# The second layer's residual addition on GpSimd, with a new sequence of steps on all engines

## The chip, the cores and the metric

One core of a Trainium2 chip runs the whole kernel. Times are device microseconds of one launch; a few runs of each kernel are timed, and the median counts. One more execution was recorded by the profiler, and the rows further down come from it. TensorE (PE; its weight loads are PEld) multiplies matrices into PSUM, VectorE (DVE) and ScalarE (ACT) work on SBUF and PSUM, GpSimd (POOL) on SBUF alone, and SyncE (SP) starts most transfers. Each engine works through its own list of instructions in order and waits for semaphores that others raise.

## The reference

Two layers follow each other on 2048 tokens (32 sequences of 64) of width 256. The first is a decoder block with two experts, chosen by token type; the second mixes in the encoder's 128-wide memory through a gate.

```python
vm = expert_mask(token_type_ids)                  # which expert a token takes
x = rms_norm(h, ln_in_w)
q, k, v = split(where(vm, x @ v_qkv, x @ l_qkv))  # 16 heads of 16
ctx = sdpa(rotary(q), rotary(k), v, causal=True)
h = h + where(vm, ctx @ v_dense, ctx @ l_dense)
cctx = sdpa(rms_norm(h, ln_post_cross_w) @ cq_w, ck, cv)   # ck, cv from encoder_outputs @ ckv_w
h = h + cctx @ cdense_w
mi = rms_norm(h, ln_post_attn_w)
h = h + where(vm, (silu(mi @ v_gate) * (mi @ v_up)) @ v_down, (silu(mi @ l_gate) * (mi @ l_up)) @ l_down)
# second layer
memory_proj = memory @ W_mem.T
attn = softmax(h @ memory_proj.T / sqrt(256))
memory_context = attn @ memory_proj
gate = sigmoid(concat(h, memory_context) @ W_gate + b_gate)
fused = h + gate * memory_context
out = fused * rsqrt(mean(fused ** 2) + 1e-6) * norm_w
```

## The kernel before

The tokens form 16 tiles of 128 rows, and two tiles make a group. The kernel has no loop on the chip: every engine has a hand-written list of steps, `ORDER`, in stages W0 to W7, MID and L1, and `run` issues them one after the other. An entry such as `score:4` is the step `score` of tile 4 on that engine; a step of the same name on another engine is its part of the same work. A stage's name orders the text only: an engine that is done with its W3 list goes on with W4.

**The q stage (W0 and W1).** Tokens are sorted by expert, so that a tile needs the weights of one expert. The places come from `rank` to `rank6` on VectorE. Tiles 0 to 3 are taken unsorted with both experts; the other twelve are scattered to DRAM by GpSimd (`x_sort`), read back by SyncE (`q_in`), transposed (`q_T`), multiplied (`q_qk` for q and k, `q_v` for v), scaled (`q_out`) and stored (`q_st`). GpSimd gathers them again in token order (`get`, only after every `q_st`). A float32 weight is used as a rounded part and a residual, made by ScalarE and VectorE in `wsplit` after its load `load_w`. `load_wa` and `load_wb` load the small weights, `masks` makes the causal and block masks, `table` the rotary table.

**Attention of a tile.** `rope` (VectorE three products and k's sum, GpSimd q's sum), `qkT`, `score_a` and `score` (TensorE), `score` (VectorE a maximum and a subtraction for each half, ScalarE the exponential), `probT`, `pv`, `ctxT`, `dense`; then cross attention: `h1T`, `cproj`, `cscore_a`, `cscore`, `cprobT`, `cpv`, `cctxT`, `cdense`. The result is scattered by expert (`sort`).

**Expert layer of a sorted tile.** `m_in` (which waits for the sorted rows and, for the first three tiles, for the last weight residual), `m_sq`, `miT`, `gu0`, `gu1`, `gu2` (gate and up in three column chunks, the last the shortest), `hT0`, `hT1`, `down`, `m_out`. From W2 on these steps lie between those of attention, one pair of tiles with two sorted tiles, W2 to W7; MID holds the last five sorted tiles.

**Second layer (L1), a tile i.** GpSimd gathers its rows (`h3_in`). TensorE and ScalarE: `h3T`, `mscore`, `attnT`, `mctx`, `gate`, for tiles 8 to 15 also `hw`; VectorE takes the maximum, the normalisation and the bias sum in between. VectorE's `fuse` (L1290 to L1296) makes (tanh + 1) times the context and adds the residual row `h3[i]`; ScalarE's `fuse` (L927) squares and sums it, GpSimd's `fuse` (L1414 to L1419) takes the power -1/2 in two small instructions, VectorE's `fin` (L1298) multiplies by it and by `w_norm`, and SyncE's `store` writes the tile. A bank or buffer `u` serves tile u and tile u + 8; the later tile waits in `h3T` for `gm_ready` and in VectorE's `gate` for `ss4` of the earlier one.

## Time and profile before

| | |
|---|---|
| median of 3 runs | 465.54 us (464.41 to 465.74) |
| the profiled execution | 464.0 us |
| its span, first to last instruction | 461.9 us |
| busy: TensorE, VectorE, ScalarE, GpSimd | 409.3, 355.3, 245.9, 128.6 us |
| mean granted clock of TensorE | 0.986 |

The page gives each engine's busy time over the whole span. Because the stages have different limits, it is read together with stretches of the span: a line of such a view names the stretch and its length, then the busy time of PE, PEld, DVE, ACT and POOL with the number of instructions, then the clock that TensorE was granted (1.00 is full speed), the mean busy share of the transfer engines and GB/s. A line of the timeline names the start, the duration, the engine, the program line, the operation, output<-input, the shape and how many instructions it merges, and in brackets how long the engine had been idle before it and what ended that.

### The profile page before, as it was taken

To read this page: it belongs to the slowest core of one execution; us is meant where nothing else is said; L and a number is where in the kernel's file an instruction comes from. 1 tells how busy PE (TensorE), PEld (TensorE's weight loads), DVE (VectorE), ACT (ScalarE), POOL (GpSimd) and SP (SyncE) were. 2 spreads that over 40 slices of the span, in tenths; PEclk is the share of its full clock that TensorE was granted. 3 is DMA by queue.
4 is the path that set the end of the run, shared out by engine and by line. 5 is a ranking of instruction groups with operands and counts; after the bars stand their busy time and mean duration, and the time that the engine had idled before them with its cause. 6 is when DMAs were issued, how large, how long until landed. Compare 5 with 4: busy or idle time off the path is not lost. (4 is left out here: it accounts for less than half of the span.)

```text
span 461.9 us, 10884 instructions
## 1 busy us (share of the span) xinstructions
PE 409.3 (89%) x3844; PEld 327.4 (71%) x3844; DVE 355.3 (77%) x810; ACT 245.9 (53%) x707; POOL 128.6 (28%) x246
## 2 busy tenths in 40 slices
PE   3797889998798999899999989989999899799992
PEld 2666667785577778678677867967868688687871
DVE  6889899876885898799699699779967465145785
ACT  4334578775364555555574554564554344365662
POOL 5255124032322140232213123043011300346242
PEclk9999999999999999999999999999999999989997
DMA  7913445754302220103111221021400200222022
GB/s 216 338 36 104 141 150 187 251 193 143 115 25 62 77 78 27 35 13 101 39 47 58 59 70 47 13 81 29 156 13 13 65 28 2 68 70 70 23 81 91
DMA packets 27603, 39.44 MB, mean 85 GB/s; under 512 B 4001, under 2 KB 21665, under 8 KB 27553
## 3 DMA queue, kind: packets, MB, share of 16 engines
q1 hardware_dynamic: 24416, 28.24, 19.2%
q0 software_dynamic: 3136, 10.52, 7.4%
q8 instruction: 33, 0.54, 0.5%
q14 instruction: 18, 0.14, 0.1%
HBM read 25.12 MB, written 13.63 MB: 84 GB/s over the span
## 5 line engine op out<-in xcount | busy, mean ns | idle before, releaser
L1164 DVE TENSOR_REDUCE mx<-xyz 128x8 f32<-128x512 f32 x64 | 43.7, 683 | 7.5 <-PE xyz L1521 7.4
L1166 DVE TENSOR_TENSOR E<-xyz,mx 128x512 f32<-128x512 f32 x64 | 44.3, 692 | 2.2
L1550 PE MATMUL xyz<-cst,E 128*128 128x128 f32 x256 | 36.7, 279 | 9.4 <-ACT E L837 7.2
L873 ACT ACTIVATE th<-b_ps,mrh 128x256 f32<-128x256 f32 (+1 forms) x45 | 20.1, 449 | 38.6 <-PE b_ps L1680 35.5
L1550 PEld LDWEIGHTS xyz<-cst,E 128*128 128x128 f32 x256 | 28.3, 140 | 17.5 <-ACT E L837 12.0
L1677 PE MATMUL b_ps<-w_gu_hi,ms_hi 128*128 (+2 forms) x90 | 36.4, 405 | 2.1 <-DVE hid L1250 1.6
L1521 PE MATMUL xyz<-kT,qT 32*64 32x128 f32 (+1 forms) x768 | 34.8, 319 | 1.1
L1564 PEld LDWEIGHTS xyz<-vb,kT 128*64 128x64 f32 x1024 | 31.6, 138 | 4.9 <-issue 4.4
L1564 PE MATMUL xyz<-vb,kT 128*64 128x18 f32 (+1 forms) x1024 | 33.2, 218 | 1.3 <-DVE kT L1174 0.4
L261 POOL TENSOR_TENSOR qk<-E 128x256 f32<-128x256 f32 x16 | 14.3, 891 | 70.6 <-DVE E L1146 70.5
L1677 PE MATMUL b_ps<-w_gu_lo,ms_hi 128*128 (+2 forms) x90 | 33.3, 371 | 0.0
L1521 PEld LDWEIGHTS xyz<-kT,qT 32*64 32x64 f32 x768 | 19.0, 132 | 14.1 <-PE xyz L1521 6.0
L1389 POOL TENSOR_TENSOR mvar<-mss,pow_eps 128x1 f32<-128x1 f32 x17 | 3.2, 190 | 91.3 <-ACT m_sqr L853 85.9
L1429 PE MATMUL b_ps<-w_qkv_hi,xs_hi 128*128 (+2 forms) x68 | 25.0, 367 | 3.9 <-DVE xs_lo L1105 2.3
L819 ACT ACTIVATE vb<-xyz 64x64 f32<-64x64 f32 x64 | 14.3, 224 | 23.6 <-DVE kT L267 22.5
L1429 PE MATMUL b_ps<-w_down_hi,hidT_hi 128*128 (+1 forms) x90 | 26.6, 296 | 0.2 <-DVE hidT_lo L1260 0.2
L1242 DVE SCALAR_TENSOR_TENSOR th<-th,b_ps 128x256 f32<-128x256 f32 (+1 forms) x45 | 17.4, 387 | 11.3 <-ACT th L873 11.2
L1680 PE MATMUL b_ps<-w_gu_hi,ms_lo 128*128 (+2 forms) x90 | 26.0, 370 | 0.0
L804 ACT ACTIVATE E<-E 128x512 f32<-128x512 f32 x32 | 19.8, 627 | 10.9 <-DVE E L1166 10.9
L1431 PE MATMUL b_ps<-w_down_hi,hidT_lo 128*128 (+1 forms) x90 | 25.2, 279 | 0.0
L1430 PE MATMUL b_ps<-w_down_lo,hidT_hi 128*128 (+1 forms) x90 | 25.2, 279 | 0.0
L837 ACT ACTIVATE E<-E,rstd 128x512 f32<-128x512 f32 x32 | 22.0, 716 | 5.7 <-DVE E L1166 5.3
(347 smaller groups left out, 1188.5 us busy)
## 6 DMA issues: line engine op xcount, KB each, us to landing
qkv_rows<-qrow SPq DMA_DIRECT2D x13, 384.0 KB, 2.8
xm<-h_rows SPq DMA_DIRECT2D x17, 128.0 KB, 2.1
h_rows<-xm SPq DMA_DIRECT2D x17, 128.0 KB, 2.0
x_sb<-in_x_dram SPq DMA_DIRECT2D x8, 256.0 KB, 3.1
out_dram<-over_gu_lo SPq DMA_DIRECT2D x16, 128.0 KB, 1.8
xq<-x_rows SPq DMA_DIRECT2D x13, 128.0 KB, 2.5
over_gu_hi<-in_x_dram SPq DMA_DIRECT2D x3, 512.0 KB, 8.1
ctxT_a<-in_ctxT_dram SPq DMA_DIRECT2D x8, 128.0 KB, 3.2
```

The source lines that it names most:

```text
L837: act.activation(E[t][:, b * 512:(b + 1) * 512], E[t][:, b * 512:(b + 1) * 512], ACT.Exp, scale=rstd[:, 1, t:t + 1]).then_inc(S["cexp"], 1)
L873: act.activation(th[i % 2][:, 0:w], m_banks(m)[j % 2][:, 0:w], ACT.Tanh, scale=mrh[:, m % 2:m % 2 + 1]).then_inc(S["th_ready"], 1)
L1164: dve.tensor_reduce(mx[:, t, heads], s, AX.X, ALU.max).then_inc(max_ready, 1)
L1166: dve.tensor_tensor(E[t][:, b * 512:(b + 1) * 512].rearrange("p (h k) -> p h k", k=SEQ), s, mx[:, t, heads].unsqueeze(2).to_broadcast([P, ...
L1429: pe.matmul(o, sh, mh, start=start, stop=False)
L1430: pe.matmul(o, sh, ml, start=False, stop=False)
L1431: return pe.matmul(o, sl, mh, start=False, stop=stop)
L1521: last = pe.matmul(xy[t][q, hp, o:o + w], qT[t][rows, c, q], kT[t][rows, (2 * c + b) * w:(2 * c + b + 1) * w], start=not masked, stop=True ...
L1550: last = pe.transpose(xy[t][:, a // 4, (a % 4) * P:(a % 4 + 1) * P], E[t][:, a * P:(a + 1) * P], ident)
L1564: last = pe.matmul(yz[t][q, a, 0:2 * (hd + 1)], pT[t][:, k, q], vb[t][:, b, a, :, HD - hd:HD + 1], start=True, stop=True)
L1677: pe.matmul(o, ms[m % 2][0][:, c, :], weights(s, c), start=(c == 0 and s == 0), stop=False)
L1680: last = pe.matmul(o, ms[m % 2][1][:, c, :], weights(0, c), start=False, stop=(c == HC - 1))
```

## The change

VectorE's `fuse` keeps the product and loses the addition of the residual row. A new step `join` on GpSimd waits for the product (`gm_ready`), adds z and `h3[i]` in the same shape and raises `fused_ready`, for which ScalarE's square waits as before. All five lists of `ORDER` are written anew, for every stage, with the same steps otherwise. Among the moves: in W0 ScalarE does `q_out:0` ahead of `wsplit:4`, VectorE does `pos` first and `rank2` and `table` ahead of `wsplit:1`, SyncE issues `load_wa` ahead of `load_w:1` and `load_wb` in W0, not W1; at the end of W1 TensorE does `q_v:20` and `q_qk:20` ahead of `cproj:3`, VectorE `q_out:20` ahead of `cscore:2`, and `miT:0` comes ahead of `cctxT:3`; in the middle pairs TensorE does `probT` and `cprobT` of the first tile ahead of `gu2` and `cscore` of the first tile ahead of `cscore_a` of the second.

```diff
@@ ORDER, W0 @@
         sp="""
-            load_types:0 load_rk:0 load_id:0 q_in:0 load_ln:0 load_w:0 load_w:1 q_in:1 load_w:2 load_w:3
-            load_xs:1 q_in:2 load_zero:0 load_xs:2 load_xs:3 load_cst:0 load_w:4 load_ca:0 load_w:5 q_in:3 load_wa:0 load_w:7 load_w:6
-            q_in:4 q_in:5 q_in:6 load_w:9 load_x:0""",
+            load_types:0 load_ln:0 q_in:0 load_rk:0 q_in:1 load_w:0 load_id:0 load_wa:0 load_w:1 load_w:2
+            load_w:3 load_zero:0 load_xs:1 load_w:4 q_in:2 load_w:5 load_w:7 q_in:3 load_ca:0 load_wb:0
+            load_cst:0 load_xs:2 load_xs:3 q_in:4 load_w:6 q_in:5 q_in:6 q_in:7""",
         act="""
-            q_sq:0 wsplit:0 q_T:0 q_sq:1 wsplit:1 wsplit:2 wsplit:3 wsplit:4 q_T:1 q_T:2 wsplit:5 q_out:0 rope:0
-            q_sq:2 q_out:2 qkT:0 qkT:1 q_out:4 score:0 score:1 probT:0 probT:1 q_T:3 rope:1 q_sq:3 q_out:6 ctxT:0
-            q_sq:4 q_T:4 ctxT:1 q_sq:5 q_out:8 q_T:5 h1T:0 wsplit:6 h1T:1 dense:0 dense:1 cproj:0 cproj:1 q_sq:6
-            q_sq:7 q_T:6 q_out:9 cscore:0 q_T:7 cscore:1 cprobT:0 q_out:10 wsplit:7 wsplit:8 wsplit:9 cprobT:1
-            q_sq:8 q_sq:9 q_T:8 rope:2 cctxT:0 q_out:11 cctxT:1""",
+            q_sq:0 q_sq:1 q_T:0 wsplit:0 wsplit:1 q_T:1 wsplit:2 wsplit:3 q_out:0 q_T:2 q_out:2 q_sq:2 q_sq:3
+            wsplit:4 rope:0 qkT:0 qkT:1 q_out:4 score:0 wsplit:5 probT:0 score:1 probT:1 q_T:3 rope:1 q_out:6
+            ctxT:0 q_sq:4 q_T:4 ctxT:1 q_out:8 q_T:5 q_sq:5 wsplit:6 q_sq:6 h1T:0 h1T:1 dense:0 dense:1
+            cproj:0 cproj:1 q_T:6 q_sq:7 q_sq:8 cscore:0 q_out:9 wsplit:7 q_T:7 q_sq:9 cscore:1 q_out:10
+            cprobT:0 wsplit:8 cprobT:1 q_out:11 q_T:8 rope:2 cctxT:0 wsplit:9 cctxT:1""",
         dve="""
-            route_t:0 rank:0 q_T:0 wsplit:0 wsplit:1 rank2:0 wsplit:2 wsplit:3 rank3:0 q_out:0 q_T:1 pos:0 masks:0
-            q_out:1 table:0 rope:0 q_T:2 q_out:2 q_out:3 rope:1 qkT:0 qkT:1 q_out:4 score:0 score:1 q_out:5 probT:0
-            probT:1 q_T:3 pv:0 rank4:0 wsplit:4 pv:1 wsplit:5 q_out:6 ctxT:0 q_out:7 q_T:4 ctxT:1 q_out:8 rank5:0
-            q_T:5 dense:0 dense:1 q_out:9 rank6:0 q_T:6 cscore:0 q_out:10 cscore:1 q_T:7 cprobT:0 rope:2 rope:3
-            q_out:11 cprobT:1 cpv:0 q_T:8 wsplit:6 cpv:1 q_out:12 wsplit:7 wsplit:8 cdense:0 cdense:1""",
+            route_t:0 pos:0 rank:0 wsplit:0 q_T:0 rank2:0 table:0 wsplit:1 wsplit:2 wsplit:3 q_out:0 q_T:1
+            rank3:0 q_out:1 q_out:2 rope:0 q_T:2 q_out:3 rope:1 masks:0 qkT:0 qkT:1 q_out:4 score:0 score:1
+            q_out:5 probT:0 probT:1 q_T:3 rank4:0 pv:0 wsplit:4 q_out:6 ctxT:0 pv:1 q_out:7 wsplit:5 q_T:4
+            ctxT:1 q_out:8 rank5:0 q_T:5 dense:0 dense:1 q_out:9 rank6:0 q_T:6 cscore:0 q_out:10 cscore:1
+            cprobT:0 q_T:7 rope:2 rope:3 q_out:11 cprobT:1 cpv:0 q_T:8 wsplit:6 cpv:1 q_out:12 wsplit:7
+            cdense:0 qkT:2 q_T:9""",
         pe="""
-            rank:0 q_T:0 q_T:1 q_v:0 q_qk:0 q_v:1 q_T:2 q_qk:1 q_qk:2 table:0 q_v:2 q_v:3 q_qk:3 q_qk:4 q_v:4
-            qkT:0 qkT:1 score_a:0 score_a:1 score:0 score:1 q_v:5 q_qk:5 probT:0 probT:1 q_T:3 pv:0 q_qk:6 pv:1
-            ctxT:0 q_v:6 q_qk:7 q_v:7 ctxT:1 q_T:4 q_v:8 q_qk:8 q_T:5 dense:0 dense:1 q_v:9 h1T:0 h1T:1 cproj:0
-            cproj:1 q_T:6 cscore_a:0 cscore_a:1 cscore:0 cscore:1 q_qk:9 q_v:10 q_T:7 cprobT:0 q_qk:10 q_v:11
-            cprobT:1 cpv:0 q_qk:11 q_T:8 cpv:1 cctxT:0 q_v:12 qkT:2 cctxT:1 cdense:0""",
+            rank:0 q_T:0 q_T:1 table:0 q_v:0 q_qk:0 q_qk:1 q_v:1 q_v:2 q_qk:2 q_T:2 q_qk:3 q_v:3 q_qk:4 q_v:4
+            qkT:0 qkT:1 score_a:0 score:0 score_a:1 q_v:5 score:1 q_qk:5 probT:0 probT:1 q_T:3 pv:0 q_v:6 pv:1
+            q_qk:6 ctxT:0 q_qk:7 q_v:7 q_T:4 ctxT:1 q_v:8 q_qk:8 q_T:5 dense:0 dense:1 q_v:9 h1T:0 h1T:1
+            cproj:0 cproj:1 q_T:6 cscore_a:0 cscore_a:1 cscore:0 cscore:1 q_v:10 q_qk:9 cprobT:0 q_T:7 q_qk:10
+            cprobT:1 q_v:11 q_qk:11 cpv:0 q_T:8 cpv:1 cctxT:0 q_v:12 qkT:2 cctxT:1 cdense:0""",
...
@@ ORDER, W1: the end of VectorE and of TensorE @@
         dve="""
...
-            q_out:17 q_T:14 dense:2 dense:3 wsplit:15 q_out:18 q_T:15 q_out:19 wsplit:16 wsplit:17 q_T:16 cscore:2
-            q_out:20 cscore:3 cprobT:2 cprobT:3 wsplit:18 wsplit:19 cpv:2 cpv:3""",
...
+            ctxT:3 q_out:17 q_T:14 wsplit:13 q_out:18 q_T:15 q_out:19 wsplit:14 dense:3 q_T:16 wsplit:15
+            wsplit:16 wsplit:17 q_out:20 cscore:2 cscore:3 cprobT:2 cprobT:3 wsplit:18 wsplit:19 cpv:2 cpv:3""",
         pe="""
...
-            cscore_a:2 q_T:16 cscore_a:3 cscore:2 cscore:3 q_v:20 q_qk:20 cprobT:2 cprobT:3 cpv:2 cpv:3 fold:0
-            cctxT:2 cctxT:3 cdense:2""",
...
+            cscore:2 q_T:16 q_qk:19 q_v:20 h1T:3 q_qk:20 cproj:3 cscore_a:3 cscore:3 fold:0 cprobT:2 cprobT:3
+            cpv:2 cpv:3 cctxT:2 miT:0 cctxT:3""",
...
@@ ORDER, W5, one pair of the middle: TensorE @@
         pe="""
-            miT:6 cdense:9 qkT:11 score_a:10 score:10 gu0:6 score_a:11 score:11 gu1:6 gu2:6 probT:10 probT:11
-            hT0:6 pv:10 pv:11 hT1:6 ctxT:10 ctxT:11 down:6 dense:10 dense:11 h1T:10 miT:7 cproj:10 h1T:11 gu0:7
-            cproj:11 cscore_a:10 cscore_a:11 cscore:10 cscore:11 gu1:7 gu2:7 cprobT:10 cprobT:11 hT0:7 hT1:7
-            cpv:10 cpv:11 down:7 cctxT:10 cctxT:11""",
+            cdense:8 cdense:9 qkT:11 score_a:10 score:10 gu0:6 score_a:11 score:11 gu1:6 probT:10 gu2:6
+            probT:11 hT0:6 pv:10 pv:11 hT1:6 ctxT:10 down:6 miT:7 ctxT:11 dense:10 dense:11 h1T:10 gu0:7
+            cproj:10 h1T:11 cscore_a:10 cscore:10 cproj:11 cscore_a:11 cscore:11 gu1:7 cprobT:10 gu2:7
+            cprobT:11 hT0:7 cpv:10 hT1:7 cpv:11 down:7 cctxT:10 miT:8""",
...
@@ ORDER, L1 @@
         act="""
-            h3T:0 h3T:1 mem:6 mscore:0 h3T:2 mscore:1 attnT:0 h3T:3 attnT:1 mctx:0 h3T:4 mem:7 mscore:2 mscore:3
-            mctx:1 h3T:5 gate:0 attnT:2 attnT:3 gate:1 h3T:6 mscore:4 h3T:7 mscore:5 h3T:8 mctx:2 mscore:6
-            mscore:7 mctx:3 attnT:4 attnT:5 hw:8 fuse:0 mctx:4 gate:2 h3T:9 mscore:8 fuse:1 attnT:6 attnT:7 fuse:2
-            mctx:5 mctx:6 mctx:7 h3T:10 gate:3 gate:4 gate:5 gate:6 h3T:11 gate:7 attnT:8 h3T:12 h3T:13 h3T:14
-            hw:9 hw:10 hw:11 hw:12 h3T:15 mscore:9 fuse:3 hw:13 fuse:4 mctx:8 hw:14 mscore:10 hw:15 mscore:11
-            mscore:12 mscore:13 attnT:9 attnT:10 attnT:11 fuse:5 mctx:9 mscore:14 mscore:15 fuse:6 attnT:12
-            attnT:13 mctx:10 gate:8 gate:9 mctx:11 fuse:7 attnT:14 attnT:15 fuse:8 fuse:9 mctx:12 mctx:13 gate:10
-            gate:11 mctx:14 mctx:15 fuse:10 fuse:11 gate:12 gate:13 gate:14 fuse:12 fuse:13 gate:15 fuse:14
-            fuse:15""",
+            mem:6 h3T:0 mscore:0 h3T:1 h3T:2 attnT:0 mctx:0 mscore:1 mscore:2 h3T:3 attnT:1 attnT:2 mctx:1
+            gate:0 h3T:4 mem:7 mctx:2 h3T:5 mscore:3 h3T:6 h3T:7 mscore:4 attnT:3 mscore:5 mctx:3 gate:1 h3T:8
+            attnT:4 attnT:5 h3T:9 mscore:6 mscore:7 gate:2 mctx:4 gate:3 mctx:5 hw:8 fuse:0 attnT:6 mctx:6
+            fuse:1 fuse:2 mscore:8 h3T:10 gate:4 hw:9 attnT:7 h3T:11 gate:5 gate:6 hw:10 mctx:7 mscore:9
+            mscore:10 hw:11 fuse:3 h3T:12 h3T:13 h3T:14 attnT:8 attnT:9 gate:7 mscore:11 hw:12 fuse:4 hw:13
+            hw:14 h3T:15 mctx:8 mctx:9 mscore:12 mscore:13 fuse:5 attnT:10 attnT:11 mscore:14 fuse:6 mctx:10
+            hw:15 gate:8 attnT:12 gate:9 mscore:15 mctx:11 fuse:7 fuse:8 gate:10 mctx:12 fuse:9 gate:11
+            attnT:13 attnT:14 mctx:13 gate:12 fuse:10 mctx:14 attnT:15 fuse:11 gate:13 mctx:15 fuse:12 gate:14
+            fuse:13 gate:15 fuse:14 fuse:15""",
         dve="""
-            mscore:0 mscore:1 attnT:0 attnT:1 mscore:2 mscore:3 attnT:2 gate:0 attnT:3 fuse:0 gate:1 mscore:4
-            mscore:5 mscore:6 mscore:7 attnT:4 attnT:5 attnT:6 attnT:7 gate:2 fuse:1 mscore:8 fuse:2 gate:3 fin:0
-            attnT:8 fuse:3 gate:4 fuse:4 gate:5 gate:6 fuse:5 fuse:6 gate:7 fuse:7 mscore:9 mscore:10 attnT:9
-            mscore:11 mscore:12 mscore:13 attnT:10 attnT:11 attnT:12 fin:1 attnT:13 fin:2 fin:3 mscore:14
-            mscore:15 gate:8 attnT:14 attnT:15 gate:9 fin:4 fin:5 fuse:8 fuse:9 gate:10 gate:11 fin:6 fin:7
-            fuse:10 fuse:11 gate:12 fin:8 fin:9 gate:13 fuse:12 fuse:13 gate:14 fin:10 fin:11 gate:15 fuse:14
-            fuse:15 fin:12 fin:13 fin:14 fin:15""",
+            mscore:0 attnT:0 mscore:1 mscore:2 attnT:1 attnT:2 gate:0 fuse:0 mscore:3 attnT:3 mscore:4
+            mscore:5 gate:1 attnT:4 fuse:1 attnT:5 mscore:6 gate:2 mscore:7 attnT:6 attnT:7 gate:3 fuse:2
+            gate:4 mscore:8 fuse:3 fin:0 gate:5 gate:6 fuse:4 fuse:5 mscore:9 mscore:10 attnT:8 fuse:6 attnT:9
+            attnT:10 gate:7 mscore:11 fuse:7 attnT:11 mscore:12 mscore:13 attnT:12 fin:1 mscore:14 fin:2 fin:3
+            fin:4 attnT:13 gate:8 fin:5 attnT:14 gate:9 mscore:15 fuse:8 fuse:9 fin:6 gate:10 attnT:15 fuse:10
+            gate:11 fuse:11 gate:12 fuse:12 fin:7 fin:8 gate:13 fuse:13 fin:9 gate:14 fuse:14 gate:15 fin:10
+            fuse:15 fin:11 fin:12 fin:13 fin:14 fin:15""",
         pool="""
-            h3_in:0 h3_in:1 h3_in:2 h3_in:3 h3_in:4 h3_in:5 h3_in:6 h3_in:7 h3_in:8 h3_in:11 h3_in:12 h3_in:9
-            h3_in:10 h3_in:13 fuse:0 fuse:1 h3_in:14 h3_in:15 fuse:2 fuse:3 fuse:4 fuse:5 fuse:6 fuse:7 fuse:8
-            fuse:9 fuse:10 fuse:11 fuse:12 fuse:13 fuse:14 fuse:15""",
+            h3_in:0 h3_in:1 h3_in:2 h3_in:3 h3_in:4 h3_in:5 h3_in:6 h3_in:7 h3_in:8 h3_in:9 h3_in:10 h3_in:11
+            join:0 join:1 join:2 h3_in:12 fuse:0 fuse:1 h3_in:13 h3_in:14 h3_in:15 join:3 join:4 join:5 fuse:2
+            join:6 join:7 fuse:3 fuse:4 fuse:5 fuse:6 join:8 join:9 fuse:7 fuse:8 join:10 fuse:9 join:11
+            join:12 fuse:10 fuse:11 join:13 fuse:12 join:14 fuse:13 join:15 fuse:14 fuse:15""",
         pe="""
-            h3T:0 h3T:1 mscore:0 mscore:1 h3T:2 attnT:0 h3T:3 mscore:2 attnT:1 mctx:0 mscore:3 h3T:4 mctx:1 gate:0
-            h3T:5 gate:1 attnT:2 attnT:3 h3T:6 h3T:7 mscore:4 mscore:5 h3T:8 mscore:6 mctx:2 mscore:7 hw:8 mctx:3
...
+            h3T:0 mscore:0 h3T:1 h3T:2 attnT:0 mscore:1 mctx:0 mscore:2 h3T:3 gate:0 attnT:1 attnT:2 h3T:4
+            mscore:3 mctx:1 mctx:2 h3T:5 h3T:6 gate:1 h3T:7 mscore:4 mscore:5 attnT:3 mscore:6 mscore:7 mctx:3
...
@@ VectorE @@
@@ -1292,8 +1296,6 @@
         dve.wait_ge(S["tz_ready"], tl(n, t))
         dve.scalar_tensor_tensor(out=z[u], in0=z[u], scalar=1.0, in1=L[u][:, 0:H],
                                  op0=ALU.add, op1=ALU.mult).then_inc(S["gm_ready"], 1)
-        dve.wait_ge(S["gm_ready"], tl(n, t))
-        dve.tensor_tensor(h3[i], z[u], h3[i], ALU.add).then_inc(S["fused_ready"], 1)
...
@@ GpSimd @@
+    def join(n, t):
+        i, (u, turn) = index(n, t), late_set(n, t)
+        pool.wait_ge(S["gm_ready"], tl(n, t))
+        pool.tensor_tensor(h3[i], z[u], h3[i], ALU.add).then_inc(S["fused_ready"], 1)
+
...
-    run("pool", pool, dict(x_sort=x_sort, q_sq=q_sq, get=get, rope=rope_add, dense=dense, sort=sort, m_sq=m_sq, h3_in=h3_in, fuse=fuse))
+    run("pool", pool, dict(x_sort=x_sort, q_sq=q_sq, get=get, rope=rope_add, dense=dense, sort=sort, m_sq=m_sq, h3_in=h3_in, join=join, fuse=fuse))
```

## Rows read from the trace of the kernel before

**Rows 1.** The page: busy us, share and instructions of each engine, and one costly group.
```profile
PE 409.3 (89%) x3844; PEld 327.4 (71%) x3844; DVE 355.3 (77%) x810; ACT 245.9 (53%) x707; POOL 128.6 (28%) x246
...
L1164 DVE TENSOR_REDUCE mx<-xyz 128x8 f32<-128x512 f32 x64 | 43.7, 683 | 7.5 <-PE xyz L1521 7.4
```
**Rows 2.** Stretches: length, busy us (instructions) per engine, TensorE's granted clock, DMA share, GB/s.
```profile
0.00:66.00 66.00, 48.65 (x385) 37.53 (x386) 56.31 (x136) 30.12 (x76) 26.48 (x57) 1.00 0.50 158
200.00:236.00 36.00, 34.09 (x336) 26.94 (x336) 30.28 (x67) 20.47 (x57) 9.18 (x16) 1.00 0.21 64
399.00:462.00 63.00, 50.90 (x286) 39.48 (x283) 35.65 (x112) 33.66 (x140) 27.79 (x48) 0.92 0.22 67
```
**Rows 3.** Timeline of the end: start, us, engine, line, tiles, [idle before].
```profile
450.28 1.03 PE L1781 MATMUL b_ps<-w_gate,over_att 128*128 128x256 f32 x4
...
452.00 1.03 PE L1781 MATMUL b_ps<-w_gate,over_att 128*128 128x256 f32 x4
...
453.27 0.19 POOL L1417 TENSOR_TENSOR var<-ss,pow_eps 128x1 f32<-128x1 f32 x1 [2.77 <-ACT over_att L930]
...
453.54 0.55 POOL L1419 TENSOR_TENSOR rstd<-var,pow_eps 128x1 f32<-128x1 f32 x1
...
456.11 0.69 POOL L1419 TENSOR_TENSOR rstd<-var,pow_eps 128x1 f32<-128x1 f32 x1
456.83 0.48 DVE L1301 SCALAR_TENSOR_TENSOR over_gu_lo<-over_gu_hi,rstd,w_norm 128x256 f32<-128x256 f32 x1 [0.44 <-POOL rstd L1419]
```
**Rows 4.** TensorE's waits over the span: us in total, times, longest.
```profile
PE xyz L1550 <- ACT E L837: 7.2, 14, 1.4
```
**Rows 5.** Stretches around two drops of the granted clock, columns as before.
```profile
120.00:125.00 5.00, 3.05 (x24) 2.18 (x22) 3.79 (x12) 0.45 (x2) 0.89 (x1) 0.97 0.45 136
125.00:130.00 5.00, 4.90 (x62) 3.18 (x60) 3.82 (x10) 3.53 (x13) 2.46 (x5) 0.68 0.00 0
...
406.00:408.00 2.00, 1.65 (x8) 1.41 (x8) 0.89 (x5) 1.39 (x5) 1.69 (x2) 0.50 0.44 127
```
**Rows 6.** One line, two engines: duration ns min/median/max, first and last start.
```profile
L261 DVE TENSOR_TENSOR qk<-E x16: 424/424/426, 23.8 to 318.2; 128x256 f32<-128x256 f32 x16
L261 POOL TENSOR_TENSOR qk<-E x16: 872/893/911, 23.9 to 318.4; 128x256 f32<-128x256 f32 x16
```
**Rows 7.** Timeline, GpSimd and VectorE: rotary steps at 68 and 123 us.
```profile
68.67 0.91 POOL L261 TENSOR_TENSOR qk<-E 128x256 f32<-128x256 f32 x1 [6.87 <-DVE E L1146]
...
68.90 1.22 DVE L1144 TENSOR_TENSOR E<-qkv,rope 128x512 f32<-128x512 f32 x1
...
123.92 0.69 DVE L1144 TENSOR_TENSOR E<-qkv,rope 128x512 f32<-128x512 f32 x1 [0.98 <-DMA qkv<-qkv_rows,slot_q]
```
**Rows 8.** Timeline, TensorE at the start of the second layer.
```profile
403.63 0.44 PE L1733 MATMUL xyz<-cst,over_gu_hi 128*128 128x128 f32 x2 [0.94 <-DMA over_gu_hi<-h_rows,slot_i]
```
**Rows 9.** Timeline of the opening: VectorE, ScalarE, TensorE.
```profile
9.10 1.94 DVE L1090 SCALAR_TENSOR_TENSOR w_qkv_lo<-raw,ln,w_qkv_hi 128x768 fp32r<-128x768 f32 x2
...
13.05 1.94 DVE L1090 SCALAR_TENSOR_TENSOR w_qkv_lo<-raw,ln,w_qkv_hi 128x768 fp32r<-128x768 f32 x2
...
17.77 0.63 ACT L747 ACTIVATE w_dense_hi<-raw 128x512 fp32r<-128x512 f32 x1 [5.51 <-DMA raw<-in_L_xattn_v_dense_dram]
...
20.14 0.50 PE L1429 MATMUL xyz<-w_qkv_hi,xs_hi 128*128 128x512 f32 x1 [2.65 <-ACT qkv L779]
...
30.52 1.42 PE L1521 MATMUL xyz<-kT,qT 32*64 32x128 f32 x48
```
**Rows 10.** Timeline, GpSimd at the end of the q stage.
```profile
117.26 1.03 POOL L1371 DMA_INDIRECT qkv<-qkv_rows,slot_q  x1 [1.96 <-DMA qkv_rows<-qrow]
```
**Rows 11.** Timeline, TensorE: the cross scores of two tiles.
```profile
58.95 1.84 PE L1521 MATMUL xyz<-kT,qT 32*64 32x256 f32 x32
```
**Rows 12.** Chain of waits, merged: one gu2 step.
```profile
377.24 0.64 PE xyz L1677 x4
377.88 0.32 PE xyz L1680 x2
```

196 lines of the change are left out of this document (99 added, 97 removed).

## Prediction

> **What bounds the kernel now.** I read the page's busy shares first, then stretches by stage, then TensorE's waits, then the second layer instruction by instruction. TensorE is busy 89% of the span and VectorE 77% [rows 1], but these averages mix three situations [rows 2]. In the opening 66 us VectorE is the fuller engine (56.3 us busy against 48.7 on TensorE). In the middle, a pair of tiles takes 36 us, of which TensorE works 34.1 and VectorE 30.3: the two share the bound, and 1.9 us per pair is all that a better order could recover on TensorE. In the second layer (from 399 us) TensorE works 50.9 of 63 us, VectorE only 35.7 and GpSimd 27.8. There the chain of waits runs on TensorE up to the last gates and then through VectorE, ScalarE and GpSimd to the last final multiplication [rows 3]. So VectorE has room exactly where the change unloads it: taking 16 additions from it there shortens nothing by itself. What decides is the new sequence, and what GpSimd does at the very end.
>
> TensorE's largest single reason to wait is the cross attention's exponentials (7.2 us over 14 times) [rows 4]. Two places cost clock as well: after the thin stretch from 120 to 125 us (3.05 us busy) the granted clock is 0.68 in the next 5 us, and in the first tiles of the second layer it is 0.50 for 2 us, which is the lower level, 1.2 GHz [rows 5].
>
> **The moved addition.** On VectorE a 128x256 sum of two SBUF tiles takes 424 ns, on GpSimd 893 ns: the rotary addition runs in both places, 16 times each [rows 6]. So 16 x 0.42 = 6.8 us leave VectorE and 16 x 0.89 = 14.3 us go to GpSimd, 27.8 + 14.3 = 42 of 63 us. Neither sum is on the path while TensorE paces the stage. For the join I take 0.89; the bounds are 0.87 and 0.91, the extremes of those sixteen.
>
> The two engines also block each other. Undisturbed, the rotary product takes 0.69 us; the one that began while GpSimd was inside its 0.91 us addition took 1.22, and its end at 70.12 is 0.54 us after GpSimd's, most of an undisturbed product [rows 7]. The final multiplications (two SBUF operands, 0.48 us) will meet joins in the same way, sixteen against sixteen, in either direction. The Trainium skill ("SBUF — State Buffer", Who interferes with whom) states it as a rule: a VectorE instruction with two SBUF inputs contends with a GpSimd instruction that reads SBUF. By that rule every meeting costs the later one its whole remaining wait; the one row agrees, and the rule would put the tail term below at its upper end.
>
> At the end of the layer gates leave TensorE 1.72 us apart (450.28 to 452.00) [rows 3]. GpSimd's work per tile becomes join 0.89 + sum 0.19 + power 0.55 + two gaps like the 0.08 between sum and power = 1.79 us [rows 3, 6]: more than the pace by 0.07. Worked through for the last eight tiles, with each engine in its new order, GpSimd is never idle again from join:8 on; the last tile's gate, tanh and product (three steps of 0.42) end 1.3 us after TensorE, but GpSimd comes out of fuse:13 only at 1.6, and then follow join:15, fuse:14, fuse:15 and the final: 1.6 + 0.95 + 0.8 + 0.85 + 0.5 = 4.7 us behind TensorE's end, against 457.31 - 453.03 = 4.28 us now [rows 3]: +0.4. With one final multiplication ahead of the last join (0.48) and one stretched power (0.69 instead of 0.55 [rows 3]) it is +1.0. Bounds +0.3 and +2.9 (eight meetings of 0.3 on top of eight times 0.07); I take **+0.9**, near the one-meeting case, since only a few of the finals are left by then. By the page "GPSIMD Engine Reference" of the Trainium skill (Performance versus the Vector engine), which puts the ratio at 1.96 rather than the 2.1 of these rows, the join would be 0.83 us, the pace would just be held and this term would be +0.3.
>
> VectorE's queue behind the join: h3T of the tile eight later waits for gm_ready, which still comes from VectorE, so no bank is held longer. ScalarE's squares now wait for GpSimd, and behind them in ScalarE's order stand conversions that TensorE needs: fuse:8 stands ahead of gate:10 and mctx:12. ScalarE reaches gate:10 as it becomes ready, so I price this at nothing; the cover is TensorE's gate:11 (1.72 us), and without it each late square would cost a part of 0.9 us. The gathers h3_in:12 to 15 now stand behind join:2 and fuse:0, fuse:1 on GpSimd; their readers come after gate:7, so again nothing.
>
> **The new sequence, by stage.**
> *Second layer, start.* Now mscore:0 stands behind h3T:1, for which TensorE waits 0.94 us on a gather [rows 8]; in the new order mscore:0 comes before it and the chain of the first tile starts that much earlier, on a TensorE with nothing else to do. **-0.9** (bounds 0, if the third gather is then late, and -1.9, with the half clock of [rows 5] avoided).
>
> *Opening.* ScalarE now holds q_out:0 behind a weight split that waits 5.51 us for its load, and TensorE waits 2.65 us for that q_out [rows 9]. The new order has q_out:0 ahead of it. But VectorE's second weight residual (now done with the first at 11.04) comes behind rank2 and table, which take 2.1 us (10.95 to 13.05) [rows 9], so it ends near 14.1, and q_v:0's second half starts 3.1 us later; the load of w_cq, w_ckv and w_cdense also moves ahead of the second weight. Gain and loss meet. In the first scores the new order gives back a little more: score:0 stands ahead of score_a:1, whose products are a third of the 48 that now take 1.42 us [rows 9], so VectorE's first reduction can begin 0.5 us earlier. The first scatter, x_sort:4, starts later behind rank3, but GpSimd then waits less for rope:0, and I let the end of the scatters stand. 3.1 - 2.65 - 0.5 = -0.05, **0.0** in the sum (bounds -3.1, if the later residual costs nothing, and +3.1, if only it counts).
>
> *End of the q stage.* The last stored tile holds up a gather on GpSimd (1.96 us), the gather behind it holds up a rotary step on VectorE (0.98 us), and TensorE's thin stretch is there [rows 5, 7, 10]. In the new order q_v:20 and VectorE's q_out:20 come before cscore:2, 2.7 us of VectorE work earlier (two maxima and two subtractions of 0.68 [rows 1]). The wait for the first sorted tile stays: m_in:0 still waits for the last weight residual, and miT:0 even stands two steps earlier, ahead of cctxT:3 and cdense:2, two short steps. The thin stretch has 1.95 us idle and the half clock behind it costs (1 - 0.68) x 4.9 = 1.6, together 3.5. I take **-2.0**: the 0.98, and 1.0 for idle time and clock. Bounds -3.5 and +1.0.
>
> *Pairs in the middle.* In five of six pairs the new order gives TensorE cscore of the first tile before cscore_a of the second, so VectorE's reductions can start one group of eight products earlier: a quarter of 1.84 us [rows 11], 0.46, or 2.8 over six pairs. VectorE, at 30.3 of 36 us, can use perhaps a third: **-1.0**. Bounds -2.8 and +6.0, below.
>
> **Sum.** 0.0 - 2.0 - 1.0 - 0.9 + 0.9 = -3.0 us. The profiled execution took 464.0 us, of which 461.9 are its span and 2.1 lie around it, so it would be 461.0. The median of the runs, 465.54, is 1.5 above the profiled one; on it the forecast is **462.5 us**.
>
> **Rivals.**
> *TensorE reaches the probabilities too early (slower).* In the new order probT and cprobT of the first tile stand ahead of gu2, which is 1.0 us of TensorE work (0.64 + 0.32 [rows 12]) that now fills the wait for the exponentials. If VectorE is no earlier than now, TensorE waits up to that long once a pair and the filler comes too late to help: up to 6 x 1.0 = +6.0 instead of -1.0, which makes +4.0 and 469.5. It decides from a third of a microsecond a pair on: 6 x 0.33 cancels the other terms' -2.0. For it: VectorE's 30.3 of 36 us, and that cross attention already waits behind gu2. Against it: the same order starts the reductions earlier, and gu2 still comes before the second tile's transposes.
>
> *The gains are hidden (no change).* The sorted tile stays late because its load hangs on the last residual, the q stage gives 0.5, the opening and the pairs nothing, and start and tail of the second layer cancel: -0.5 to -1.0, some 464.8. For it: the bounds of the opening and of the pairs have both signs, and none of the terms is a whole removed step.
>
> *GpSimd becomes the end.* If every final meets a join, the tail is +2.9 instead of +0.9: -1.0, 464.5. For it: one stretched product [rows 7], and a power of 0.69 us beside finals [rows 3]. Against: VectorE is idle over a third of this stage, so most finals find GpSimd in its small operations.
>
> **Numbers.** Forecast and its neighbourhood 0.50, TensorE too early 0.22, hidden 0.20, GpSimd's end 0.08. What a measurement of this kernel can tell from no change is 0.3%, 1.4 us, so below 464.1 is faster and above 466.9 slower. The forecast's 0.50 is 0.45 faster and 0.05 no change; too early 0.20 slower and 0.02 no change; hidden 0.14 no change and 0.03 to either side; GpSimd's end 0.05 no change and 0.03 faster. Together: faster 0.51, same 0.26, slower 0.23. The forecast's own range is 458.5 to 465. The range over the cases is 457.0 to 468.0: it leaves out a tenth on either side, where several opening and middle terms reach their bounds together.
>
> **What would show it.** Right: joins near 0.89 us, 16 on GpSimd; TensorE's end in the second layer about 0.9 us nearer to its start; the last final multiplication 4.7 to 5.6 us behind TensorE's end; no 2.65 us wait for q_out and more idle time before 14 us instead; the clock after the q stage above 0.68; waits for the cross attention's exponentials below 7.2 us. Wrong: TensorE waiting more for ScalarE's exponentials in the pairs, joins over 1.0 us or finals of about 0.9 us, ScalarE waiting for GpSimd ahead of mctx, or the first products later by 3 us with nothing won back by 66 us.

## The result and the profile after

The changed kernel takes 457.86 us (median of 4 runs, 457.44 to 459.55) against 465.51 us before (464.41 to 465.74): 0.9853 of the time, 95% interval 0.9823 to 0.9883, or 7.65 us less. The forecast was 3.0 us less. The profiled executions are 5.8 us apart (spans 461.9 and 456.1); the kernel before ranged from 461.0 to 471.7 us over all later measurements, in part for a reason that the opening shows below.

The page of the changed kernel, as [rows 1]:

```profile
PE 413.8 (91%) x3844; PEld 330.0 (72%) x3844; DVE 352.4 (77%) x794; ACT 246.7 (54%) x707; POOL 143.1 (31%) x262
```

VectorE has its 16 additions less and GpSimd 14.5 us more, as intended; but VectorE's busy time falls by 2.9 us, not by the 6.8 of those additions, as other VectorE steps of the second layer take longer beside a join (last section). To see where the 5.8 us come from, both spans are cut at the same pieces of work. The view is that of stretches [rows 2]; the cuts are where VectorE's last maximum of the first pair's self scores ends, then of its cross scores, of the second pair's cross scores, the third pair's self scores and the eighth pair's cross scores, then the last residual of the first layer, the first and the last gated product of the second layer, and the end. The kernel before:

```profile
0.00:36.04 36.04, 23.79 (x168) 17.90 (x168) 29.10 (x72) 14.36 (x29) 17.84 (x41) 1.00 0.60 193
36.04:65.60 29.56, 24.46 (x215) 19.32 (x216) 26.85 (x64) 15.54 (x48) 8.63 (x17) 1.00 0.37 112
65.60:116.17 50.57, 46.81 (x450) 36.34 (x450) 42.50 (x82) 36.84 (x94) 12.99 (x28) 1.00 0.63 203
116.17:133.97 17.80, 15.19 (x178) 11.04 (x177) 14.37 (x31) 8.69 (x24) 6.77 (x9) 0.90 0.24 75
133.97:348.32 214.35, 200.77 (x2194) 161.89 (x2193) 178.74 (x385) 115.12 (x325) 47.91 (x87) 1.00 0.18 54
348.32:396.26 47.94, 44.61 (x338) 38.72 (x337) 28.04 (x66) 19.45 (x49) 6.68 (x17) 1.00 0.10 31
396.26:412.80 16.54, 13.46 (x87) 11.27 (x87) 3.63 (x15) 9.03 (x26) 8.59 (x9) 0.90 0.28 81
412.80:454.60 41.80, 40.18 (x225) 30.95 (x223) 29.83 (x93) 26.19 (x114) 17.16 (x35) 1.00 0.19 61
454.60:461.90 7.30, 0.00 (x0) 0.00 (x0) 2.19 (x6) 0.73 (x4) 2.04 (x5) 0.58 0.21 72
```

The changed kernel, same cuts:

```profile
0.00:35.58 35.58, 24.46 (x168) 19.25 (x168) 29.49 (x72) 14.31 (x31) 16.88 (x40) 1.00 0.69 212
35.58:63.55 27.97, 24.68 (x216) 19.32 (x215) 26.73 (x63) 16.18 (x49) 10.15 (x18) 1.00 0.37 120
63.55:114.85 51.30, 48.61 (x457) 37.81 (x456) 42.38 (x82) 36.91 (x92) 15.36 (x29) 1.00 0.56 186
114.85:132.21 17.36, 14.16 (x174) 11.09 (x175) 14.88 (x31) 8.79 (x25) 4.73 (x7) 0.80 0.34 98
132.21:342.26 210.05, 202.59 (x2185) 160.64 (x2184) 178.63 (x384) 115.79 (x326) 50.38 (x91) 1.00 0.18 54
342.26:390.24 47.98, 45.97 (x349) 40.35 (x348) 28.02 (x67) 19.52 (x49) 5.74 (x14) 1.00 0.10 31
390.24:405.96 15.72, 12.71 (x83) 10.64 (x83) 3.22 (x13) 7.61 (x23) 7.65 (x8) 0.89 0.26 76
405.96:448.03 42.07, 40.67 (x223) 30.89 (x221) 26.36 (x81) 27.11 (x118) 29.47 (x51) 1.00 0.18 57
448.03:456.10 8.07, 0.00 (x0) 0.00 (x0) 2.63 (x5) 0.51 (x2) 2.76 (x5) 0.57 0.29 97
```

Line by line, after minus before: -0.46, -1.59, +0.73, -0.44, **-4.30**, +0.04, -0.82, +0.27, +0.77. Three quarters of the gain lie in the fifth line, the six pairs of tiles in the middle, where the forecast had 1.0 us.

That line hides two kinds of halves. From the end of a pair's self scores to the end of its cross scores TensorE has the dense and expert products; from there to the next pair's self scores VectorE has the rotary steps, masks and maxima. Added up over the six halves of the first kind and the five of the second (stretches of the kernel before, then of the changed kernel, first kind above second in each):

```profile
sum 127.18, PE 118.72 PEld 96.93 DVE 95.05 ACT 66.98 POOL 25.55; mean PE 19.79 PEld 16.15 DVE 15.84 ACT 11.16 POOL 4.26
...
sum 87.17, PE 82.05 PEld 64.96 DVE 83.68 ACT 48.14 POOL 22.36; mean PE 16.41 PEld 12.99 DVE 16.74 ACT 9.63 POOL 4.47
```
```profile
sum 123.47, PE 118.81 PEld 93.72 DVE 95.08 ACT 67.27 POOL 29.57; mean PE 19.80 PEld 15.62 DVE 15.85 ACT 11.21 POOL 4.93
...
sum 86.58, PE 83.78 PEld 66.92 DVE 83.56 ACT 48.52 POOL 20.81; mean PE 16.76 PEld 13.38 DVE 16.71 ACT 9.70 POOL 4.16
```

In the first kind TensorE alone was the bound, with 127.18 - 118.72 = 8.46 us idle, and VectorE was idle for 32; 3.71 us of the 4.30 come from there, and TensorE's idle time in it falls to 123.47 - 118.81 = 4.66 us. In the second VectorE was busy 83.68 of 87.17 us and still is: 0.59 us. TensorE's waits over the fifth line say what went; the kernel before, then the changed one:

```profile
PE xyz L1550 <- ACT E L837: 4.9, 10, 1.1
PE xyz L1599 <- DVE h L1194: 3.1, 4, 0.9
```
```profile
PE xyz L1436 <- DVE attT_lo L1203: 1.5, 3, 0.7
PE xyz L1528 <- ACT qT L835: 1.1, 3, 0.4
```

The waits for the cross exponentials (4.9 us, now 0.5) and for the residuals ahead of the second h1T (3.1 us) are gone; 1.5 and 1.1 us of new ones stand in their place.

### The profile page after: what moved, and what is told of

It reads as the page before. It is cut to its first block, busy times and chain, and to the rows that moved or that the text cites. A ratio compares the mean times of both kernels' runs of the same rounds, so it can differ in the third digit from the quotient of the medians.

```text
span 456.1 us, 10886 instructions
## 1 busy us (share of the span) xinstructions
PE 413.8 (91%) x3844; PEld 330.0 (72%) x3844; DVE 352.4 (77%) x794; ACT 246.7 (54%) x707; POOL 143.1 (31%) x262
## 4 chain that ended last, share of the span: by engine, by line
PE 69%; DVE 18%; ACT 4%; issue 3%; DMA 3%; POOL 1%; SPq 0%; POOLq 0%; DVEq 0%; ACTq 0%
PE b_ps L1684 7%; PE xyz L1528 7%; PE xyz L1571 6%; PE xyz L1557 5%; PE b_ps L1436 4%; PE b_ps L1437 4%; PE b_ps L1438 4%; PE b_ps L1687 3%; DVE mx L1168 3%; DVE E L1170 3%; PE xyz L1436 2%; PE xyz L1788 2%; PE xyz L1786 2%; PE xyz L1437 2%; PE xyz L1438 2%
## 5 line engine op out<-in xcount | busy, mean ns | idle before, releaser
L1528 PE MATMUL xyz<-kT,qT 32*64 32x128 f32 (+1 forms) x768 | 41.1, 320 | 4.2 <-ACT qT L835 1.6
L1557 PE MATMUL xyz<-cst,E 128*128 128x128 f32 x256 | 35.4, 277 | 3.8 <-ACT E L841 1.8
L1571 PEld LDWEIGHTS xyz<-vb,kT 128*64 128x64 f32 x1024 | 32.7, 140 | 4.6 <-issue 3.7
L1528 PEld LDWEIGHTS xyz<-kT,qT 32*64 32x64 f32 x768 | 20.1, 130 | 21.2 <-PE xyz L1528 10.9
L1571 PE MATMUL xyz<-vb,kT 128*64 128x18 f32 (+1 forms) x1024 | 35.0, 220 | 0.5 <-DVE kT L1220 0.2
```

What stands on the lines that cost most here:

```text
L1528: last = pe.matmul(xy[t][q, hp, o:o + w], qT[t][rows, c, q], kT[t][rows, (2 * c + b) * w:(2 * c + b + 1) * w], start=not masked, stop=True ...
L1557: last = pe.transpose(xy[t][:, a // 4, (a % 4) * P:(a % 4 + 1) * P], E[t][:, a * P:(a + 1) * P], ident)
L1571: last = pe.matmul(yz[t][q, a, 0:2 * (hd + 1)], pT[t][:, k, q], vb[t][:, b, a, :, HD - hd:HD + 1], start=True, stop=True)
```

## The experiments

Ratios are to the kernel before in the same runs, whose median was 463.94 to 464.66 there (465.51 beside the changed kernel); a difference from the changed kernel's 457.86 us is one between separate measurements. The six middle pairs are always the stretch of the fifth line above: 214.35 us in the old sequence, 210.05 in the new.

### Is it the engine of the addition?

**The addition alone (join_alone).** Old sequence, joins on GpSimd.

```diff
 pool L1
-h3_in:13 fuse:0 fuse:1 h3_in:14 h3_in:15 fuse:2 fuse:3 ...
+join:0 fuse:0 join:1 fuse:1 join:2 h3_in:13 h3_in:14 h3_in:15 fuse:2 join:3 fuse:3 ...
```

> The addition alone on GpSimd, every other step where it was (GpSimd's join:0 to join:2 stand ahead of the gathers h3_in:13 and h3_in:14, which would otherwise wait for steps behind them). Theory A (the gain lies in the sequence; the engine of the addition shortens nothing): between 465 and 468 us, that is 0 to 2.5 us slower than before, with the second layer ending later and everything ahead of it unchanged. Rival B (the 6.8 us that leave VectorE are the gain): 458 to 461 us.

476.7 us, ratio 1.0267 (1.0191 to 1.0342). Both failed: B has the wrong sign, A's size is far off. GpSimd (POOL) and ScalarE late in its second layer:

```profile
452.74 0.72 POOL L1410 TENSOR_TENSOR over_gu_hi<-late,over_gu_hi 128x256 f32<-128x256 f32 x1
453.50 0.42 ACT L925 ACTIVATE late<-over_gu_hi 128x256 f32<-128x256 f32 x1 [1.29 <-POOL over_gu_hi L1410]
453.82 0.19 ACT L925 ACTIVATION_READ_ACCUMULATOR late<-over_gu_hi 128x1 f32 x1
454.08 0.19 POOL L1415 TENSOR_TENSOR var<-ss,pow_eps 128x1 f32<-128x1 f32 x1 [0.62 <-ACT late L925]
454.35 0.55 POOL L1417 TENSOR_TENSOR rstd<-var,pow_eps 128x1 f32<-128x1 f32 x1
454.87 0.72 POOL L1410 TENSOR_TENSOR over_gu_hi<-late,over_gu_hi 128x256 f32<-128x256 f32 x1
```

Join, square, sum, power and only then the next join: 454.87 - 452.74 = 2.13 us a tile against 1.72 between TensorE's gates, and ScalarE stands still for each join, with conversions that TensorE needs queued behind its square.

**Joins one step ahead (join_ahead).**

```diff
 pool L1
-join:3 fuse:3 join:4 fuse:4 join:5 fuse:5 ...
+join:3 fuse:2 join:4 fuse:3 join:5 fuse:4 ...
```

> The old sequence with the addition on GpSimd once more, but each tile's join stands one step ahead: join:3 before fuse:2, join:4 before fuse:3 and so on, no longer join, fuse, join, fuse. Theory H (the 12 us of the run with the addition alone are a loop: join 0.72, ScalarE's square and its read 0.6, the sum and the power 0.8, then the next join, 2.13 us a tile against TensorE's 1.72): the loop is broken, the time falls to 465 to 468 us. Rival I (ScalarE's squares stand too early in the old order whatever GpSimd does): 471 us or more.

470.78 us, 1.0151 (1.0075 to 1.0227): between the two. Breaking the loop returns some 6 of the 12 us; for the rest ScalarE's waits for joins are still 10.7 us (17.5 in join_alone), with its squares where the old order has them, though this run does not take those waits away.

**The new sequence with the addition on VectorE (order_alone).** No join; VectorE adds in `fuse`.

> The changed kernel's sequence with the addition back on VectorE, in its old place behind the gated product. Theory A: 456.5 to 458.5 us, the changed kernel's 457.86 or up to 1 us less, as the tail of the second layer is rid of 0.42 us a tile on GpSimd. Rival B: 461 to 465 us, most of the gain lost.

458.6 us, 0.9885 (0.9832 to 0.9938), the changed kernel's time within the spread. Its last two stretches, gates and tail, against 42.07 and 8.07:

```profile
408.40:450.70 42.30, 40.69 (x223) 30.92 (x221) 30.12 (x95) 27.00 (x118) 19.42 (x36) 1.00 0.18 57
450.70:457.80 7.10, 0.00 (x0) 0.00 (x0) 2.52 (x7) 0.51 (x2) 1.69 (x4) 0.62 0.33 111
```

The join costs 0.97 us in the tail and gives 0.23 back ahead of it. B has fallen: the move of the addition is not where the time comes from.

**The new second layer alone (new_l1).** Old lists to the end of MID, new L1 with join.

> The old sequence up to the end of the first layer, the new second layer with the addition on GpSimd. Theory A (the trace after: start of the second layer 0.8 us earlier, its tail 0.8 us longer): 465 to 466 us, no change. Rival B (the second layer as a whole is where the time comes from): 458 to 461 us.

467.62 us, a median without much meaning: two executions took 462.82 and 463.62 us at a mean granted clock of 0.985 and more, two 471.63 and 472.12 us at 0.972 and less, against 464.66 (461.6 to 465.38) before. The verdict is unclear; even the quicker two are only 1.0 and 1.8 us below the median before, so no gain of 4 us and more is in it.

### Is it the middle, and what in it?

**The six middle stages alone (middle_only).** Old everything, addition on VectorE, but lists W2 to W7 new (SyncE's from W3 on).

> The kernel before, addition on VectorE and old opening, q stage, last stage and second layer, with nothing new but the sequence of the six middle stages (and SyncE's queue of loads new from the second of them on). Theory A: 4.0 to 4.8 us less than the kernel before in the same runs (a ratio near 0.990), all of it between the third pair's self scores and the eighth pair's cross scores. The prediction's size for this term: 1.0 us less (0.998). Rival C (the middle gains only behind the new opening): within 0.5 us.

459.76 us, 0.9905 (0.9872 to 0.9939). Its middle:

```profile
133.88:343.86 209.98, 202.54 (x2185) 160.61 (x2184) 178.66 (x384) 115.79 (x326) 50.57 (x91) 1.00 0.17 54
```

4.37 us less than before, with nothing else changed: the term is real by itself, and C has fallen. The runs below take single moves back in TensorE's list; what the new lists of the other engines add in these stages was not tried by itself.

**One filler taken back (h1_pair),** in all six pairs, TensorE's list only:

```diff
 pe W2
-dense:4 dense:5 h1T:4 down:0 cproj:4 h1T:5 miT:1
+dense:4 dense:5 h1T:4 h1T:5 down:0 cproj:4 miT:1
```

> The changed kernel, but on TensorE the second transpose of each pair's first residuals (h1T of the odd tile) stands directly behind the first again, ahead of down or gu0 that the new sequence puts between them; six pairs. Theory A1 (what the middle gains comes from TensorE work put into its waits for VectorE's residuals, 0.66 to 0.88 us each before): TensorE's wait ahead of these transposes is back at 0.6 to 0.9 us in four to six pairs, the stretches from self scores to cross scores are 0.5 to 0.9 us longer each, and the time is 460 to 463 us. Rival A2 (the filler only moves the wait, and the gain is in the order of the scores and of gu2): 457.5 to 459 us.

467.63 us, 1.0095 (1.006 to 1.0131): 9.8 us above the changed kernel, slower than before. Its middle and the first of TensorE's waits in it:

```profile
132.69:351.58 218.89, 203.62 (x2185) 160.63 (x2184) 178.66 (x385) 115.69 (x326) 50.39 (x91) 1.00 0.16 52
```
```profile
PE xyz L1597 <- DVE h L1189: 6.7, 6, 2.0
```

The wait is there in all six pairs, 6.7 us against 3.1 in four pairs before, and the middle is 8.84 us longer. The edit goes beyond the old order, which too had products between the two h1T in W3 and W5. Why the wait is also longer in two of the other pairs (1.4 and 2.0 us, for 0.7 and 0.9 before) was not settled.

**The scores taken back (cscore_back):**

```diff
 pe W2
-h1T:5 miT:1 cscore_a:4 cscore:4 cproj:5 gu0:1 cscore_a:5 cscore:5
+h1T:5 miT:1 cproj:5 cscore_a:4 cscore_a:5 cscore:4 cscore:5 gu0:1
```

> The changed kernel, but on TensorE cproj, cscore_a, cscore and the gu0 beside them take the old order among themselves in the middle pairs (cscore of the first tile behind cscore_a of the second). The prediction's term (VectorE's cross maxima start a quarter of 1.84 us later, a third of it on the path): 458.5 to 459.5 us. If the whole quarter is on the path in every pair: 460 to 461.5 us. If it is hidden: 457.5 to 458.5 us.

467.29 us, 1.0075 (1.0054 to 1.0096). Middle 218.50 us, with these waits first:

```profile
PE xyz L1548 <- ACT E L832: 5.7, 12, 0.7
PE xyz L1605 <- ACT qT L822: 5.6, 6, 1.6
```

The edit changes five pairs; W4 has the scores as before in both sequences. Two things come back, of about the same size. The cross exponentials are late in twelve places (5.7 us against 0.5 in the changed kernel): this fits VectorE's earlier start, as the prediction had it, but is far larger. And cproj waits 5.6 us for ScalarE's copies of h1T, once in each of these pairs and twice in W5, since the first tile's scores no longer stand as work for TensorE while the second tile's copy is made: that the prediction did not have. The edit moves cproj as well as cscore (and gu0 in three pairs); it doesn't part them.

**gu1 and gu2 taken back (gu2_back):** `gu1:1 cprobT:4 gu2:1 cprobT:5` becomes `gu1:1 gu2:1 cprobT:4 cprobT:5`, and the like for probT.

> The changed kernel, but on TensorE gu0, gu1, gu2 and the transposes of the probabilities take the old order among themselves in the middle pairs (gu2 ahead of both transposes where it was so, gu1 ahead of probT in two pairs). The prediction's slower rival (TensorE reaches the probabilities too early, up to 1 us a pair): faster than the changed kernel, 452 to 456 us. Theory A (gu1 and gu2 between the two transposes fill the wait for the second half of the exponentials): 459 to 462 us, with ScalarE's exponentials as TensorE's longest wait again. No effect: 457.5 to 459 us.

460.72 us, 0.9936 (0.9908 to 0.9963); middle 211.52 us, 1.47 more than the changed kernel. The prediction's slower rival has the wrong sign: gu2 between the transposes is a gain, a small one.

**One filler put into the old order (down_between):**

```diff
 pe W2 (W4 and W7 alike)
-ctxT:4 ctxT:5 down:0 dense:4 dense:5 h1T:4 h1T:5
+ctxT:4 ctxT:5 dense:4 dense:5 h1T:4 down:0 h1T:5
```

> The kernel before with one thing of the new sequence: in three pairs of the middle (the third, fifth and eighth pair of tiles) down of the earlier tile stands on TensorE between the two h1 transposes and no longer ahead of the two dense products. Theory A1: TensorE's three waits of 0.66 to 0.88 us ahead of these transposes go, and the time falls by 1.5 to 2.6 us against the kernel before in the same runs. Rival A2 (dense earlier makes VectorE's residual wait elsewhere, or the pair is bound by VectorE): within 0.5 us of it.

464.83 us, 1.0035 (1.0011 to 1.0059): nothing gained, and the middle is 215.94 us, 1.59 longer. Two of its waits there:

```profile
PE xyz L1423 <- DVE attT_lo L1193: 3.7, 6, 0.8
...
PE xyz L1593 <- DVE h L1188: 0.7, 1, 0.7
```

The wait for the residual fell from 3.1 to 0.7 us, and dense, without down ahead of it, now waits 3.7 us for VectorE's half of attT. A filler that is only moved moves the wait; in these three pairs the new sequence puts hT1 in that place, and in its middle this wait is 1.5 us.

### Opening and q stage

**Old start, new rest (old_w01),** both first stages old.

> The old sequence through the opening and the q stage (first two stages), the new one from there on, with the addition on GpSimd. Theory A (4.3 us of the 5.8 us between the traces come from the pairs of tiles in the middle, 1.8 us from the two stages ahead): 459 to 461 us. Rival C (the pairs only pass on what the opening gained): 463 to 465 us.

471.29 us, 1.0158 (1.0102 to 1.0214). Inconclusive: SyncE runs ahead of the engines, and cut at the same place its mixed queue delays weight loads, for one of which ScalarE waits 4.4 us. **The same with SyncE's list old for one stage longer (old_start_sp):**

> The old sequence through the opening and the q stage once more with the new one from there on, but with the queue of loads (SyncE) in its old order for one stage longer, as it runs ahead of the engines and the earlier mixture delayed its loads. Theory A: the maxima of the fourth to eighth pair gain the 4.3 us as in the changed kernel, and the time is 459.5 to 462 us, that is the opening and the q stage are worth 2 to 4 us. Rival C (the middle's order only pays behind the new opening): 463.5 us or more.

461.39 us, 0.9962 (0.9927 to 0.9998), its middle 209.95 us, as in the changed kernel: the 3.5 us above that kernel's median lie outside the middle, and the opening and the q stage are what the edit changed. **New start, old rest (start_only):**

> The kernel before, addition on VectorE, with nothing new but the opening and the q stage (and SyncE's queue of loads new for one stage longer). From the two runs with the old start: 2 to 4 us less than the kernel before in the same runs (0.991 to 0.996), 1.5 us and more of it ahead of the first self scores where the old opening has its low clock, and nothing from the end of the q stage. The prediction's size for these two terms together: 2.0 us less, all from the end of the q stage.

462.07 us, 0.996 (0.9925 to 0.9996), 2.2 us less than before in those runs. The two together, 2.23 and middle_only's 4.54, make 6.8 of the 7.65 us.

**One step of the opening (qout_first):**

```diff
 act W0
-wsplit:3 wsplit:4 q_T:1 q_T:2 wsplit:5 q_out:0 rope:0
+wsplit:3 q_T:1 q_T:2 q_out:0 wsplit:4 wsplit:5 rope:0
```

> The kernel before with one thing of the new opening: ScalarE's q_out:0 stands ahead of the two weight splits wsplit:4 and wsplit:5, the first of which waits 5.5 us for its load. Theory F (TensorE's 2.65 to 2.78 us wait for q_out:0, and the fall of the granted clock behind it that most executions show at 21 us, are what the new opening saves): that wait goes, the clock from 20 to 24 us is 1.00, the first self scores end 1.5 to 3 us earlier than 37.5 us and the time is 1.4 to 3 us below the kernel before. Rival G (VectorE's second weight residual sets the start of these products anyway): within 0.7 us of it.

463.24 us, 0.9975 (0.9943 to 1.0007): 1 us less, not beyond its interval, although its first self scores end at 34.71 us, 1.3 earlier than in the trace of the kernel before. What it led to is one reason why the kernel before varies. The opening of the kernel before and of the run new_l1 (same opening), by stretches:

```profile
20.00:22.00 2.00, 1.85 (x8) 1.30 (x8) 1.97 (x8) 0.09 (x1) 1.10 (x2) 1.00 0.90 356
22.00:24.00 2.00, 2.00 (x16) 1.90 (x16) 1.93 (x6) 1.55 (x5) 0.07 (x1) 1.00 0.16 55
```
```profile
20.00:22.00 2.00, 1.93 (x6) 1.26 (x6) 1.96 (x8) 0.02 (x1) 1.07 (x2) 0.74 0.81 321
22.00:24.00 2.00, 2.00 (x8) 1.72 (x8) 1.32 (x4) 1.58 (x6) 0.00 (x0) 0.50 0.15 53
```

With the old opening TensorE waits 2.5 to 3.2 us for q_out:0, and in four of eight profiles the granted clock then fell to 0.50 (1.2 GHz). The eight part by the length of that wait: 2.52, 2.65, 2.65 and 2.72 us where the clock stayed, 2.78, 2.81, 2.88 and 3.22 where it fell. The two nearest, middle_only without and new_l1 with the fall:

```profile
20.11 0.50 PE L1423 MATMUL xyz<-w_qkv_hi,xs_hi 128*128 128x512 f32 x1 [2.72 <-ACT qkv L773]
```
```profile
20.07 0.50 PE L1427 MATMUL xyz<-w_qkv_hi,xs_hi 128*128 128x512 f32 x1 [2.78 <-ACT qkv L774]
```

Eight executions are few. The first self scores end at 35.75 to 36.20 us without that fall and at 37.48 to 37.66 with it. The execution on which the forecast was built is one without. In the twelve profiles with q_out:0 moved forward (eleven new openings and this run) the clock stays at 1.00. The Trainium skill ("TensorE: Matmul & The Clock Gate", What's actually happening) says that the same kernel shows different numbers of slow matmuls from run to run. The traces agree: of eight executions with the same opening four have matmuls at the low clock there and four have none.

### End of the q stage

**miT:0 later (miT_late), and fold:0 back as well (miT_and_fold, the edit shown):**

```diff
 pe W1 and W2
-cscore:3 fold:0 cprobT:2 cprobT:3 cpv:2 cpv:3 cctxT:2 miT:0 cctxT:3 cdense:2 qkT:4 cdense:3 qkT:5 score_a:4
+cscore:3 cprobT:2 cprobT:3 cpv:2 cpv:3 fold:0 cctxT:2 cctxT:3 cdense:2 qkT:4 cdense:3 qkT:5 miT:0 score_a:4
```

> The changed kernel with two steps put otherwise at the end of the q stage: TensorE's miT:0 (and ScalarE's m_sq:0 and miT:0), which waits 2.12 us for the first sorted tile, goes behind qkT:5, so that cctxT:3, cdense:2, qkT:4, cdense:3 and qkT:5 no longer stand behind it; and fold:0 goes behind cpv:3, where it was before. Theory D (these five steps held up by one load, and the half clock from 119 to 125 us behind it, are why the end of the q stage gained nothing): the maxima of the third pair's self scores end 1 to 3 us earlier against those of the second pair's cross scores (17.36 us in the changed kernel), the clock in that stretch is above 0.80, and the time is 455 to 457 us. Rival E (VectorE's rotary steps behind the gather set the pace there): within 0.7 us of the changed kernel's 457.86.

> As the run with miT and fold, but fold:0 stays ahead of the cross probabilities. Theory D with the load alone to blame: 455 to 457 us, the same as with fold moved. If the thin stretch from 115 us on, which fold fills in the kernel before, matters as much: about 1 us more than that run, 456 to 458 us. Rival E: 457.2 to 458.5 us.

459.91 us (0.9922, 0.9885 to 0.9959) and 460.85 us (0.9931, 0.9901 to 0.9961): both slower than the changed kernel by 2 and 3 us. D has fallen. TensorE's 2.12 us wait for the sorted tile is gone, and still the stretch of 17.36 us takes 17.65 and, in miT_late:

```profile
114.26:132.93 18.67, 15.31 (x161) 9.77 (x162) 14.79 (x31) 7.88 (x22) 4.72 (x7) 0.74 0.33 91
```

VectorE's work is the same 14.8 to 14.9 us, TensorE has little to do, and its clock is 0.74 to 0.81 there. What would let TensorE keep its clock in this place was not found.

**Both, addition on VectorE (miT_fold_dve).**

> As the run with miT and fold, with the addition back on VectorE. Theory A (the engine of the addition is worth nothing in the new sequence): within 1 us of that run. Rival B (the join on GpSimd is worth something there): 1.5 us or more slower.

459.43 us, 0.9909 (0.9878 to 0.994): no difference to miT_and_fold, as A had it.

### Start of the second layer

**mem:0 and mem:1 behind down:16 (mem1_late), mem:1 alone (mem_one_late):**

```diff
 pe MID
-gu1:12 mem:0 gu2:12 ... hT0:16 mem:1 hT1:16 down:16 mem:2
+gu1:12 gu2:12 ... hT0:16 hT1:16 down:16 mem:0 mem:1 mem:2
```

> The changed kernel with mem:0 and mem:1 behind down:16 on TensorE, right ahead of mem:2, so that they cover some of TensorE's wait for the first gathers of the second layer. Theory J (that wait of 1.8 to 2.8 us and the half clock behind it, seen in all but two of the profiles so far, cost the start of the second layer 1.5 us and more): the clock in the 16 us behind the last residual of the first layer stays nearer to 1.00 and the second layer starts 1 to 3 us earlier, 455 to 457 us. Rival K (the clock falls all the same, or mem:0 and mem:1 leave a hole where they were): 457.5 to 459 us.

> The changed kernel with mem:1 alone behind down:16. Theory J: half of the effect of moving both, 456 to 457.5 us. Rival K: 457.5 to 459 us.

457.69 and 458.25 us (0.9852 and 0.9859): no gain over the changed kernel that can be told from none. The stretch from the last residual to the first gated product, of mem_one_late and of down_between (old second layer):

```profile
392.75:407.45 14.70, 11.99 (x89) 10.19 (x89) 2.99 (x13) 8.20 (x24) 7.65 (x8) 1.00 0.27 81
```
```profile
398.37:413.20 14.83, 12.15 (x87) 10.15 (x87) 3.82 (x15) 9.02 (x26) 8.58 (x9) 1.00 0.29 86
```

The stretch follows the clock: 14.4 to 15.0 us where it stays at 1.00 (new_l1 and mem_one_late, and with the old layer down_between and middle_only), 15.7 to 18.0 where it falls, as in mem1_late (15.98 at 0.89). Whether it falls was not settled by these two moves; K stands for the time. No version that was run is faster than the changed kernel beyond the spread.

## Why the prediction was wrong

**The middle pairs: -1.0 forecast, -4.3 measured. This step failed.** The prediction priced a quarter of 1.84 us that "VectorE, at 30.3 of 36 us, can use perhaps a third". It took the pair as one stretch in which "the two share the bound". The halves are bound differently: in one VectorE is idle for a quarter of the time, so there was no reason to cut the gain to a third, and TensorE's waits come off the stretch nearly in full (its idle time falls by 3.80 us, the stretch by 3.71); in the other VectorE is the bound and 0.59 us is gained. The mechanism that was priced, exponentials that come earlier, is there, but the waits for them fall by 4.4 us in all; the 3.1 us of waits for the residuals, and work for TensorE while ScalarE copies h1T, were not in the sum at all. The Trainium skill ("Perfetto Trace Analysis", Optimization Strategy) says to look for the gaps on the engine that is to be shortened within the times of the regime in question, and for what each waits on. The trace agrees: cut by halves, 3.71 of the 4.30 us come from the half with TensorE's gaps.

**The rival "TensorE too early"** had one of these moves with the sign turned: gu2_back is 2.9 us above the changed kernel's median, 1.47 of it in the middle.

**The opening: 0.0 forecast, -2.0 in the traces by the first cross scores** (-0.46 and -1.59; bound -3.1). The 2.65 us wait was read rightly and set against a residual 3.1 us later; in the changed kernel TensorE waits 2.2 us for that residual instead. The second part, 29.56 to 27.97 us, was not priced. In executions where the old opening loses its clock it is about 1.5 us more; that would be most of the 1.85 us between the difference of the medians and that of the spans, which is not shown, as the timed runs left no trace.

**The end of the q stage: -2.0 forecast, -0.44 in the traces**, and +0.73 in the stretch ahead of it. The wait that was to go did go: VectorE's rotary step no longer waits 0.98 us for the gather. But TensorE now waits 2.12 us for the first sorted tile (1.70 before), and the clock, forecast above 0.68 behind the stage, is 0.50 for 6 us within it:

```profile
119.00:121.00 2.00, 1.09 (x15) 0.75 (x13) 1.43 (x5) 0.28 (x1) 0.00 (x0) 0.50 0.26 74
121.00:123.00 2.00, 0.79 (x4) 0.79 (x5) 1.97 (x4) 0.00 (x0) 0.89 (x1) 0.50 0.02 3
123.00:125.00 2.00, 2.00 (x9) 1.67 (x8) 1.97 (x7) 0.81 (x4) 0.92 (x2) 0.51 0.00 0
```

Taking that wait away (miT_late) gained nothing, so why so little came of it stays open. The misses of this term and of the opening nearly cancel, -1.76 us together against -2.0, which is luck.

**The second layer: near in size, in part by luck.** Its start, -0.9 forecast, is -0.82, though the order's own share at full clock is 0.1 to 0.6 (14.39 and 14.70 us in new_l1 and mem_one_late against 14.83 and 15.03) and the clock fell in both traces. From the last residual to TensorE's last gate only 0.34 us is left of it (56.77 us before, 56.43 now). The tail, +0.9 forecast, is +0.77, and +0.97 against the same sequence without join; the last final ends 451.54 - 446.67 = 4.87 us behind TensorE's last gate, where 4.7 to 5.6 was forecast. The term came near although the join itself was mis-sized: 0.89 forecast with 0.87 and 0.91 as bounds, while twelve of the sixteen took 0.72 to 0.75 us and four 0.91. Eight of them, and below them the finals (nanoseconds, least, median, most):

```profile
L1419 POOL TENSOR_TENSOR over_gu_hi<-over_att,over_gu_hi x8: 719/746/911, 423.8 to 448.1; 128x256 f32<-128x256 f32 x8
```
```profile
L1303 DVE SCALAR_TENSOR_TENSOR over_gu_lo<-over_gu_hi,rstd,w_norm x16: 472/480/961, 418.8 to 451.1; 128x256 f32<-128x256 f32 x16
```

A final takes up to 0.96 us instead of 0.48 where it begins inside a join. At the end a join and the powers meet finals too, and the powers take 0.68 and 0.69 us instead of 0.55:

```profile
448.11 0.91 POOL L1419 TENSOR_TENSOR over_gu_hi<-over_att,over_gu_hi 128x256 f32<-128x256 f32 x1 [0.15 <-DVE over_att L1297]
...
449.42 0.68 POOL L1426 TENSOR_TENSOR rstd<-var,pow_eps 128x1 f32<-128x1 f32 x1
...
451.06 0.48 DVE L1303 SCALAR_TENSOR_TENSOR over_gu_lo<-over_gu_hi,rstd,w_norm 128x256 f32<-128x256 f32 x1 [0.44 <-POOL rstd L1426]
```

Where ScalarE's squares wait for GpSimd was priced at nothing "by hand"; in the new order that holds but for one wait of 1.1 us at the last tile, and join_alone shows the price without that order, 12 us.

## What to carry to other kernels

Before an average like "34 of 36 us" is used as a limit, cut the stretch where the busier engine changes; here the new order paid where one engine alone was the bound, and there the list of its waits was the sum to price. A product that fills one wait is worth its length only if the place it left is filled too: single moves here were worth nothing or less (down_between), and single reversals twice the whole gain (h1_pair, cscore_back). And a step moved to a slower engine is priced by the loop that it closes, not by its own duration: here 0.3 us more per tile became 12 us, of which joins ahead of the squares gave back half.

## What the hardware showed that was not expected

- The 128x256 addition of the join takes 0.72 to 0.75 us on GpSimd in twelve of sixteen cases, and 0.91 in the four where a final, a VectorE instruction with two SBUF inputs, had begun before it. VectorE pays as well: beside joins a final takes up to 0.96 us for 0.48, and the normalisation of the attention (L1283, 0.29 us alone) 0.77 and 1.04. All sixteen rotary additions [rows 6], from which the price was taken, run beside a VectorE instruction with two SBUF inputs. The page "GPSIMD Engine Reference" of the Trainium skill (Performance versus the Vector engine) has a ratio of 1.96 to VectorE, for a longer addition; undisturbed it is 0.73 / 0.424 = 1.7 here, and for this shape the measurement decides.
- Waits of TensorE of nearly the same length, 2.72 and 2.78 us, left the clock at 1.00 in one execution and halved it for some 3 us in another, worth about 1.5 us each time. At the start of the second layer the waits for the gathers do not tell the executions apart in this way: 2.4 us in all with no fall (middle_only), 1.6 with one (mem1_late). There the stretch takes 14.4 us at best and 18.0 at worst.
